# Attention stage of an eight-core transformer layer: blocks 0 and 1 transposed on TensorE, loads reordered, LN2 steps and the h2 transposes of pass 0 moved

### Which function is being tuned?

```python
def attn(x, B, C, D):
    state = tanh(einsum('bsd,nd->bsn', x, B))          # 2048 -> 1024
    return einsum('bsn,dn->bsd', state, C) + D * x     # 1024 -> 2048

def ffn(x, wq_gate, s_gate, wq_up, s_up, wq_down, s_down):
    gate = silu(qlinear(x, wq_gate, s_gate))           # W = (wq - 128) * scale, 2048 -> 5632
    up = qlinear(x, wq_up, s_up)
    return qlinear(gate * up, wq_down, s_down)         # 5632 -> 2048

x = L0_attn_x                                          # 16 x 2048 x 2048 float32
x = x + attn(layernorm(x), B, C, D)                    # LN1
x = x + ffn(layernorm(x), ...)                         # LN2
```

### Which lines change?

- `UNIT`, a 128 x 128 identity, is made on GpSimd; h1 of blocks 0 and 1 is turned by matmuls with it (`turn_h1`) into PSUM, and copied to `HFM1` half by ScalarE and half by VectorE (`evac_h1`). Later blocks keep the DMA transpose.
- The sync queue's first loads stand in another order: x tiles 0 to 3, B, the first half of C, then x tiles 4 to 7 between the other loads of C.
- VectorE's order in block 0 is written out, with casts, statistics and evacuations interleaved. On GpSimd each LN2 root stands further ahead among the D terms.
- `TR` and the buffers around it change places in SBUF. The h2 transposes of pass 0 no longer wait for the last B stage, and ScalarE's queue issues the first four weight loads. LN2 of block 7 moves behind the windows 1 to 4 of pass 0. The first product of a pass waits for two of the four h2 sums, the fourth for all.
- In passes 1 to 3 h2 transposes of the next pass are spaced out, and x1 loads and y stores go in groups of four.

```diff
+        UNIT = E(nc.sbuf_tensor("UNIT", [128, 128], FP16))
...
-            load_x(e, 0)
-            load_x(e, 1)
+            for gi in range(4):
+                load_x(e, gi)
             load_b(0)
-            load_x(e, 2)
-            load_x(e, 3)
             e.dma_start(out=DBC[:], in_=dbc).then_inc(dbc_in, 16)
             for n in range(1, NCH):
                 load_b(n)
+            for i in range(4):
+                load_c(i)
             load_x(e, 4)
             load_x(e, 5)
+            load_c(4)
+            load_c(5)
             for gi in (6, 7):
                 e.wait_ge(b_cast, gi + 1)
                 load_x(e, gi)
-
-            for i in range(2 * SL):
-                load_c(i)
+            load_c(6)
+            load_c(7)
             for g in range(4):
                 store_x1(0, g)
-            for g in range(4):
-                store_h2(g)
+            store_h2(0)
+            load_x_again(e, 10)
+            store_h2(1)
+            load_x_again(e, 11)
+            store_h2(2)
+            store_h2(3)
...
             wait_x_tiles_left(e)
-            e.wait_ge(mm_b_done, NCH * NBLK)
-            for n in range(NLQ):
-                load_lq(n)
             for g in range(GT):
                 e.wait_ge(h2_out[g % 2], h2_val(g))
                 load_h2(0, g)
             for n in range(NLQ, 2 * NLQ):
-                load_lq(n)
+                load_lq(e, n)
             for g in range(4):
-                if g > 0:
-                    store_h2(4 * LASTB + g - 1)
                 store_x1(LASTB, g)
-            store_h2(4 * LASTB + 3)
 
             for n in range(2 * NLQ, 4 * NQ):
-                load_lq(n)
+                load_lq(e, n)
+                if n in (4 * 5 + 3, 4 * 6 + 3, 4 * 7 + 3, 4 * 8 + 3):
+                    store_h2(4 * LASTB + n // 4 - 5)
             e.wait_ge(converted, 4 * NQ)
...
-                    if 49 <= j < 49 + GT:
+                    if j in range(50, 50 + 2 * GT, 2):
                         e.wait_ge(m_done, w_done(p, 43))
-                        load_h2(p + 1, j - 49)
-                    if j == 60:
+                        load_h2(p + 1, (j - 50) // 2)
+                    if j == 55:
                         e.wait_ge(y_added, NYP * p + 16)
...
+            def evac_h1(gi, k):
+                e.wait_ge(h1_turned, 4 * gi + k + 1)
+                bank = (4 * (gi % 2) if gi < 4 else 0) + k
+                e.activation(HFM1[:, 4 * k:4 * k + 4, gi % 4 * 128:(gi % 4 + 1) * 128],
+                             PS[:, bank, :].rearrange("p (c x) -> p c x", c=4),
+                             AF.Identity).then_inc(h1_evac_act, 1)
...
-            for t in range(4):
-                ln1_apply(t)
-                transpose_h1(e, t)
+
+            ln1_apply(0)
+            ln1_apply(1)
+            for gi in range(4):
+                evac_h1(gi, 0)
+                evac_h1(gi, 1)
+                if gi < 2:
+                    ln1_apply(gi + 2)
...
-            for b in range(NBLK):
-                nb = b + 1
+            for n in range(NCH):
+                tanh(0, n)
+            for gi in (4, 6):
+                ln1_apply(gi)
+                ln1_apply(gi + 1)
+                for t in (gi, gi + 1):
+                    evac_h1(t, 0)
...
                 ahead = 4 * (b + 2)
                 if ahead < NT:
                     load_x_again(e, ahead)
                     load_x_again(e, ahead + 1)
+                        convert(0, j)
+                ln2_square(4 * b + 1)
+                ln2_square(4 * b + 2)
...
                     convert(q + 2, 2)
                 if m == 0:
                     if q == 0:
+                        e.wait_ge(d_added, 4 * NT)
+                        e.wait_ge(sg_in, 16)
+                    if q == 26:
                         for gi in range(NT - NX, NT):
                             e.wait_ge(x1_out[gi % NX], x_val(gi))
                         e.wait_ge(h2_out[0], h2_val(NT - 2))
                         e.wait_ge(h2_out[1], h2_val(NT - 1))
                         e.wait_ge(ln2_applied, NT)
...
+            def evac_h1(gi):
+
+                for k in (2, 3):
+                    e.wait_ge(h1_turned, 4 * gi + k + 1)
+                    bank = (4 * (gi % 2) if gi < 4 else 0) + k
+                    e.tensor_copy(HFM1[:, 4 * k:4 * k + 4, gi % 4 * 128:(gi % 4 + 1) * 128],
+                                  PS[:, bank, :].rearrange("p (c x) -> p c x", c=4)).then_inc(
+                        h1_evac_dve, 1)
...
-                for t in range(GT):
-                    e.wait_ge(h2_t[t], 16 * (p + 1))
+                e.wait_ge(h2_turned, 16 * GT * (p + 1))
...
+            def first_evacs(lo, hi):
+                for m in range(lo, hi):
+                    evac_c(0, m % 4, m // 4, m)
...
+            ln1_stats(2)
+            evac_h1(0)
+            ln1_stats(3)
+            evac_h1(1)
             cast_b(0)
-            ln1_stats(2)
-            ln1_stats(3)
+            evac_h1(2)
+            evac_h1(3)
             for n in range(1, NCH):
...
+            cast_c(0)
+            cast_c(1)
+            first_evacs(0, 1)
+            cast_c(2)
+            first_evacs(1, 3)
+            cast_c(3)
+            first_evacs(3, 4)
+            ln1_stats(4)
+            first_evacs(4, 6)
+            ln1_stats(5)
+            first_evacs(6, 8)
+            cast_c(4)
+            evac_h1(4)
+            evac_h1(5)
+            cast_c(5)
+            first_evacs(8, 9)
+            ln1_stats(6)
+            first_evacs(9, 12)
+            ln1_stats(7)
+            cast_c(6)
+            evac_h1(6)
+            evac_h1(7)
+            cast_c(7)
+            first_evacs(12, 16)
+            for g in (0, 2):
+                ln2_stats(g, 16)
+                ln2_stats(g + 1, 16)
+                ln2_apply(g)
+                ln2_apply(g + 1)
+                ln1_stats(8 + g)
+                ln1_stats(9 + g)
...
-                        if g > 0 and s == 1:
+                        if b < LASTB and g > 0 and s == 1:
                             ln2_stats(4 * b + g - 1, 16 * b + 4 * g)
-                        if g > 0 and s == 3:
+                        if b < LASTB and g > 0 and s == 3:
...
-                            wait_x_tiles_left(e)
                             s1_sum(0)
                         elif m == 10:
                             s2_sum(0)
                             s3_sum(0)
                         elif m == 11:
+                            wait_x_tiles_left(e)
                             e.wait_ge(d_added, 4 * NT)
...
                     gate_up_window(p, q)
+                    if 1 <= q <= 4:
+                        ln2_stats(4 * LASTB + q - 1, 16 * NBLK)
+                        ln2_apply(4 * LASTB + q - 1)
...
+            e.memset(UNIT[:], 1.0).then_inc(constants_set, 1)
+            e.wait_ge(constants_set, 3)
+            e.affine_select(UNIT[:], UNIT[:], [[-1, 128]], ALU.is_equal, 0.0, base=0,
+                            channel_multiplier=1).then_inc(unit_made, 1)
...
+            for b in range(1, LASTB):
+                for t in range(2):
+                    for quarter in range(4):
+                        dterm(nxt + t, quarter)
+                dterm(nxt + 2, 0)
+                ln2_finish(4 * b)
+                dterm(nxt + 2, 1)
+                dterm(nxt + 2, 2)
+                dterm(nxt + 2, 3)
+                ln2_finish(4 * b + 1)
+                dterm(nxt + 3, 0)
+                dterm(nxt + 3, 1)
+                ln2_finish(4 * b + 2)
+                dterm(nxt + 3, 2)
+                dterm(nxt + 3, 3)
+                ln2_finish(4 * b + 3)
             for q in range(NQ):
                 store_pair(q)
+                if 3 <= q <= 6:
+                    ln2_finish(4 * LASTB + q - 3)
...
+            def turn_h1(gi):
+
+                e.wait_ge(unit_made, 1)
+                e.wait_ge(ln1_applied, gi + 1)
+                if gi in (2, 3):
+                    e.wait_ge(h1_evac_act, 2 * (gi - 1))
+                    e.wait_ge(h1_evac_dve, 2 * (gi - 1))
+                elif gi == 4:
+                    e.wait_ge(tanh_done, NCH)
+                elif gi > 4:
+                    e.wait_ge(h1_evac_act, 2 * gi)
+                    e.wait_ge(h1_evac_dve, 2 * gi)
+                for k in range(4):
+                    bank = (4 * (gi % 2) if gi < 4 else 0) + k
+                    for c in range(4):
+                        mm = e.matmul(PS[:, bank, c * 128:(c + 1) * 128],
+                                      HTM[gi % 4][:, (4 * k + c) * 128:(4 * k + c + 1) * 128],
+                                      UNIT[:], start=True, stop=True, skip_group_check=True)
+                    mm.then_inc(h1_turned, 1)
+
...
-                    if n == 0:
+                    if n == 0 and b < 2:
+                        e.wait_ge(h1_evac_act, 8 * (b + 1))
+                        e.wait_ge(h1_evac_dve, 8 * (b + 1))
+                    elif n == 0:
```

(176 more changed lines are left out.)

1 line of the change is left out of this document (removed).

### Where does the old version spend its time?

How to read it: one execution, slowest core, us unless ns; L and a number is a source line. 1 busy time by engine, 2 the same in 40 slices (tenths; PEclk the granted TensorE clock), 3 DMA queues, 4 the chain that set the end, 5 groups by cost and what they waited for, 6 DMA issues and landing times.

```text
span 3946.3 us, 50895 instructions; the slowest of 8 cores (3927.1 to 3946.3 us)
## 1 busy us (share of the span) xinstructions
PE 3700.5 (94%) x16880; PEld 1669.7 (42%) x17008; DVE 1989.4 (50%) x3038; ACT 888.8 (23%) x1153; POOL 680.3 (17%) x728
## 2 busy tenths in 40 slices
PE   1889987999997999999999999999999999999997
PEld 0334433444443444444444444444444444444443
DVE  4454535555542236777544345555631555555333
ACT  1323325555530002222210012222200022222000
POOL 5577640000002222111001110000011200000112
PEclk9999998999998999999999999999999999999999
DMA  8677658777779966775246842222368522222566
GB/s 266 170 213 202 206 156 282 263 263 262 265 236 302 292 206 204 240 255 198 86 155 214 231 137 86 91 91 86 133 198 217 184 91 86 86 86 96 185 194 192
DMA packets 338335, 730.59 MB, mean 185 GB/s; under 512 B 154272, under 2 KB 154272, under 8 KB 299552
## 3 DMA queue, kind: packets, MB, share of 16 engines
q1 hardware_dynamic: 258368, 532.21, 43.2%
q10 hardware_dynamic: 57536, 97.06, 8.5%
q0 software_dynamic: 22176, 98.06, 6.1%
HBM read 511.75 MB, written 181.93 MB: 176 GB/s over the span
## 4 chain that ended last, share of the span: by engine, by line
PE 76%; DMA 8%; issue 4%; SPq 4%; POOL 3%; DVE 2%; ACTq 2%; ACT 1%; POOLq 0%; DVEq 0%
PE PS L1333 53%; PE PS L1446 14%; PE PS L1400 6%; DMA out<-X1B 4%; SPq L389 4%; PE PS L1314 2%; POOL XT L1206 1%; ACTq L348 1%; DVE BNS L753 1%; DMA LQD<-wdi 1%; POOL TD L1200 1%; PE PS L1327 1%; DMA h_d<-H2T 1%; DMA XT<-cmi 0%; DMA LQ<-wgi 0%
## 5 line engine op out<-in xcount | busy, mean ns | idle before, releaser
L1333 PE MATMUL PS<-T,SB 128*128 128x512 f16 x2816 | 666.9, 380 | 24.4 <-DVE T L827 24.4
L1333 PE MATMUL PS<-TR,SB 128*128 128x512 f16 x2816 | 669.1, 381 | 17.9 <-ACT TA L674 17.9
L1333 PE MATMUL PS<-TR,BB 128*128 128x512 f16 x2816 | 667.2, 380 | 9.2 <-ACT TB L681 9.2
L674 ACT ACTIVATE TA<-PS 128x512 f32<-128x512 f32 x176 | 105.0, 597 | 1495.2 <-PE PS L1333 651.8
L1333 PEld LDWEIGHTS PS<-T,SB 128*128 128x128 f16 x2816 | 275.8, 98 | 357.8 <-issue 26.5
L1333 PEld LDWEIGHTS PS<-TR,SB 128*128 128x128 f16 x2816 | 276.1, 98 | 353.5 <-issue 24.0
L1333 PEld LDWEIGHTS PS<-TR,BB 128*128 128x128 f16 x2816 | 275.9, 98 | 343.2 <-issue 12.2
L1256 POOL TENSOR_TENSOR TMP<-TMPB,TMP 128x512 f32<-128x512 f32 x48 | 68.2, 1447 | 1625.3 <-DVE TMPB L992 1604.4
L909 DVE TENSOR_TENSOR TA<-TA,TB 128x512 f32<-128x512 f32 x176 | 121.7, 692 | 425.3 <-ACT TB L681 425.3
L1333 PE MATMUL PS<-T,BB 128*128 128x512 f16 x1408 | 334.6, 381 | 0.0
L1314 PE MATMUL PS<-HFM,WB 128*128 128x512 f16 x1024 | 227.0, 384 | 89.6 <-DMA HFM<-HTM 85.1
(11 more groups left out here) (104 smaller groups left out, 4015.3 us busy)
## 6 DMA issues: line engine op xcount, KB each, us to landing
BB<-gu_img SPq DMA_DIRECT2D x132, 1024.0 KB, 4.8
RTR<-w_img SPq DMA_DIRECT2D x120, 512.0 KB, 4.7
LQ<-wgi SPq DMA_DIRECT2D x88, 512.0 KB, 6.2
LQ<-wui SPq DMA_DIRECT2D x88, 512.0 KB, 4.5
gu_img<-BB POOLq DMA_DIRECT2D x44, 1024.0 KB, 8.2
LQD<-wdi SPq DMA_DIRECT2D x42, 1024.0 KB, 11.8
x_d<-XT SPq DMA_DIRECT2D x32, 1024.0 KB, 6.5
GA<-w_img SPq DMA_DIRECT2D x63, 512.0 KB, 5.5
```

Source lines behind the costliest of these rows:

```text
L674: e.activation(TA[q % 2][:], PS[:, bank + 1, :], AF.Identity).then_inc(v6_copied, 1)
L1333: mm = e.matmul(PS[:, bank, :], weights[:, c * 128:(c + 1) * 128], tokens(c), start=(first and c == 0), stop=(c == 7), skip_group_check=no ...
```

### What were the times without the change?

| what | before |
|---|---|
| device time, median of 3 runs | 3951.96 us (3948.13 to 3958.46) |
| the profiled execution's own time | 3947.85 us |
| span of its slowest core, on which the profile stands | 3946.3 us |
| spans of the eight cores | 3927.1 to 3946.3 us |
| PE busy | 3700.5 us (94% of the span) |
| DVE, ACT, POOL busy | 1989.4, 888.8, 680.3 us |
| mean granted TensorE clock, per core | 0.983 to 0.986 |
| DMA | 730.59 MB, mean 185 GB/s |

### What happened to the run time?

The edit saved 1.8% of the run time.

Over five rounds the changed kernel took 3888.88 us (median of all executions, 3873.84 to 4555.73). In some executions of any kernel here, that of before too, four or all eight cores run at a lower granted clock; such executions are left out of every comparison, and where only one is left no interval is given. The three that count of the changed kernel are 3873.84, 3881.72 and 3888.88 us, against 3951.96 us before. The ratio is 0.982 (95% interval 0.9803 to 0.9837), about 71 us less.

The account below looks back on a forecast made before the run. TensorE was taken to set the end, so only its idle time in the attention stage could be won: 50 + 20 + 22 = 92 us, less 12 us for contention. 3952 - 80 = 3872 us, range 3845 to 3905 us.

Parts of the forecast that it names:

- Block 0 would run its B stage from about 28 to 60 us: Start of attention: block 0's B stage, bound by loads, would run from about 28 to 60 us.
- Block 0 ends near 102 us, so a gain of about 50 us: Start: 25 MB of loads must land before block 1, which then starts near 102 us, not 153; gain about 50 us.
- Earlier LN2 roots return about 20 us: C stages: 36.6 us lost waiting for VectorE's evacuation behind late GpSimd LN2 roots; earlier roots return about 20 us.
- Of the 33.6 us of idle time ahead of and in the first window, 22 us go: Around the first product: TensorE idles 24.39 and 9.22 us; transposes during the last B stage win 22 us.
- 12 us off for contention: Deduction of 12 us: earlier stores and loads meet, and later blocks can catch up with GpSimd's D terms.
- The regrouped loads in passes 1 to 3 count as nothing: Passes 1 to 3: the regrouped loads were counted as a gain of nothing.
- the sum of 80 us: Whole kernel: total gain taken off 3952 us, from 92 us of gains less 12 us for contention.

### Why was the prediction right in total, and wrong in its parts?

The forecast was 3872 us, and the executions compared gave 3874 to 3889 us. The main cause is the start: with h1 of blocks 0 and 1 turned on TensorE and the x tiles loaded first, the first B matmul comes at 28.4 us instead of 85.6 us (medians over the cores). With the DMA transposes put back alone the kernel took 3911.6 instead of 3882 us. Behind it stand the gap between attention and the windows (21.5 us shorter) and the starts of passes 2 and 3 (about 15 us).

- **"Block 0 would run its B stage from about 28 to 60 us."** Right in time: 28.4 to 58.2 us. The reason given, that the loads bound it, did not show: its 128 matmuls took 30.35 us without a wait, and took 30.65 us before. What had held the start in the kernel before was the second of the four h1 transposes, which held ScalarE's queue for 46.0 us, with the LN1 of tiles 2 and 3 behind it. The Trainium skill, Advanced Engine Details and Errata, X-Bar Transpose (TRN2), has transpose DMAs as fast as regular ones. The traces here don't agree: the eight h2 transposes of pass 0, 4.2 MB in all, took the sync queue 28.0 us to issue in the kernel before, 150 GB/s, with the DMA engines busy for a share of 0.94, where the loads of the first 50 us ran at 321 GB/s with a share of 0.97.
- **"Block 0 ends near 102 us, so a gain of about 50 us."** This is the step that failed. It took the 25 MB of loads for the limit. Block 0 ended at 118.6 us (a gain of 32 us), and from 80 to 120 us the DMA engines were busy for a share of only 0.23. Two things that the step left out held block 0's C stage. One was GpSimd's D terms, 50 us for four tiles, with VectorE and the loads of C chained behind them: with the D terms of blocks 0 and 1 cut to 32 of 512 columns block 1 started at 109.0 us, 9.6 us sooner, and block 2 at 181.5 instead of 202.8 us, and the kernel took 3854.6 us, 27 us less. The other was the work for block 1 that VectorE, ScalarE and the turns have to do inside that C stage: TensorE waited 14.1 to 15.2 us ahead of the matmuls that turn the h1 of block 1, and with the D terms cut still 12.7 to 13.5 us (over the eight cores). Whether the turn or the order of the casts and statistics around it is to blame stays open, as with the DMA transposes put back the same C stage took 50 us too, against 60 us in the changed kernel and 35 us before. The row that pointed to the D terms had been read: GpSimd was busy for 28.54 and 26.43 us in the first two stretches of 50 us, under an idle TensorE. That work was taken for free, but it was free only while TensorE came later. The Trainium skill, GPSIMD Engine Reference, Engine selection, calls GpSimd about 2x slower than VectorE for operations with two inputs; the trace agrees, 1.26 us for a 128x512 float32 addition on GpSimd and 0.69 us on VectorE.
- **"Earlier LN2 roots return about 20 us."** The mechanism was right, the return smaller. TensorE's waits in the C stages fell from 33.0 to 26.6 us (mean over the cores), with 11.7 us of that a single wait in block 1, where the root of the first tile stood behind D terms of block 2. Blocks 2 to 7 became 9.3 us shorter. With GpSimd's old order alone put back these waits were 36.8 us and attention ended 18 us later, so the order works; but one execution of 3892.8 us, on a job where the kernel before was 9 us slower, leaves its worth for the whole kernel between 3 and 12 us. VectorE's own waits for the roots, from which the forecast started, are no measure of it: they were 70 to 78 us before and 80 to 84 us after.
- **"Of the 33.6 us of idle time ahead of and in the first window, 22 us go."** Right in size: the sum of waits in the first windows fell from 32.8 to 13.1 us (medians). Starting the h2 transposes late again, alone, cost 8 to 12 us, so other parts of the change have a share. What stayed is ScalarE's wait for the weights: 10.4 us ahead of a conversion at 572.94 us.
- **"12 us off for contention."** The term named loads and stores that meet, and later blocks that catch up with the D terms. The D terms cost more than that, 27 us by the run with them cut, and they did so in blocks 0 and 1. Of loads and stores the trace has a sign: in block 1 ScalarE waited 12.96 us for the landing of an h2 store, and the h2 stores issued from 116 to 150 us took 15.9 us to land (median), against 8.2 us (105 to 140 us) with the D terms cut. What that costs was not tried.
- **"The regrouped loads in passes 1 to 3 count as nothing."** Wrong: with loads and stores one by one again the kernel took 3896.6 us, about 15 us more. The kernel before waited 9.13 and 7.74 us for ScalarE's first copy at the starts of passes 2 and 3, because ScalarE was still issuing x1 loads, each of which waited 3.2 to 3.7 us for the landing of the y store ahead of it. These waits stood in the list of PE's waits (17.9 us for ACT TA in all) and were not followed.

So the sum of 80 us came close to the measured 70 by luck in part. The start up to block 1 was worth 18 us less than said, and blocks 2 to 7 about 11 us less; passes 0 to 3, put at nothing, gave 18 us, and the 12 us taken off match the 11 us that block 1 gave back.

### What carries over to other kernels?

Before a start-up gap is counted as won, list what the other engines do under it and how long that takes from its earliest start: here 50 us of GpSimd's work, hidden before, became a part of the next limit. Price also the work that an earlier start leaves to be done inside the next stage: here TensorE waited about 15 us for the next block's h1. A small operation that stands behind long ones in an engine's order delays all who need it, as the LN2 root behind the D terms did. Look also at engines whose queue both issues transfers and computes: a load that refills a buffer just emptied by a store waits for that store to land, and holds the engine's next copy; with stores and loads in groups the landings overlap. Waits of a few microseconds at stage starts add up like one large gap.

### What did the runs show of the hardware?

The eight DMA transposes of 524 kB each held the sync queue for 28.0 us in the kernel before and 32.2 us in the changed one, 3.5 to 4.0 us apiece, while four loads of 524 kB were issued in 2.1 us. Of the four h1 transposes issued from ScalarE's queue at the start of the kernel before, the second held it for 46.0 us, while the DMA engines moved 341 GB/s of mostly loads; the others held it for 1.6 to 7.5 us. Beside GpSimd's D terms a cast of C (128x2048, float32 to bfloat16) took up to 2.10 us on VectorE, and 1.22 us with these terms cut. After idle time TensorE ran slower for a while: the granted clock was 1.00 until the 24.39 us gap of the kernel before, and 0.50 for the first 3.7 us behind it, the lower of the two levels (1.2 and 2.4 GHz). The first eight matmuls there took 3.57 us, and later groups of eight 1.89 us, so a gap costs more than its length.
